# Attention and sign-FFN block on eight cores: FFN weight transposed by DMA instead of TensorE, with the begin and the early slots reordered

**Profile.** One profiled execution on the slowest core, in us unless ns is written; L12 is line 12 of the kernel. 1 busy time (PEld: TensorE's weight loads), 2 busy tenths in 40 slices (PEclk: granted clock), 3 DMA queues, 4 the chain that ended last, 5 costly groups with the idle time before them and its releaser, 6 DMA issues.

```text
span 345.9 us, 5783 instructions; the slowest of 8 cores (342.6 to 345.9 us)
## 1 busy us (share of the span) xinstructions
PE 310.4 (90%) x1872; PEld 157.3 (45%) x1872; DVE 155.9 (45%) x348; ACT 155.7 (45%) x295; POOL 71.5 (21%) x82
## 2 busy tenths in 40 slices
PE   2897999998997297999999999999999999998960
PEld 1545874444553143444444544444444444444420
DVE  4305222354665115135270836171525778755560
ACT  1204221234666425344636554646345764565450
POOL 7920039800120000000100322120121332130010
PEclk9999999999999698999999999999999999999995
DMA  5999999999599932033331563132332484441323
GB/s 154 200 194 257 170 165 167 168 172 136 65 140 118 180 65 47 16 91 63 96 97 22 164 169 63 41 106 41 122 61 76 109 175 140 112 109 45 95 121 121
DMA packets 51533, 40.24 MB, mean 116 GB/s; under 512 B 41112, under 2 KB 41136, under 8 KB 51504
## 3 DMA queue, kind: packets, MB, share of 16 engines
q0 software_dynamic: 11328, 29.89, 38.9%
q1 hardware_dynamic: 40176, 9.98, 17.7%
HBM read 34.09 MB, written 8.39 MB: 123 GB/s over the span
## 4 chain that ended last, share of the span: by engine, by line
PE 77%; DMA 10%; POOL 3%; ACT 3%; DVE 2%; issue 2%; SPq 0%; DVEq 0%; ACTq 0%; POOLq 0%
PE pb L270 24%; PE pb L361 17%; PE pb L300 14%; PE pb L339 14%; DMA row<-x 7%; PE pb L253 4%; DMA pT<-pn 4%; PE pb L325 2%; PE pb L288 2%; POOL wq_sb L813 1%; POOL row L773 1%; DVE row L642 1%; ACT junk L468 1%; DVE ssum L610 1%; ACT ao L458 1%
## 5 line engine op out<-in xcount | busy, mean ns | idle before, releaser
L361 PE MATMUL pb<-swt_sb,cT 128*128 128x512 bf16 x256 | 59.1, 387 | 1.9 <-ACT swt_sb L492 1.9
L339 PE MATMUL pb<-wo_sb,ao 128*128 128x512 bf16 x256 | 58.0, 379 | 2.8 <-ACT ao L458 2.8
L300 PE MATMUL pb<-wv_sb,xfm 128*128 128x512 bf16 x256 | 58.9, 384 | 0.0
L270 PE MATMUL pb<-xfm,wk_sb 128*128 128x512 bf16 x256 | 56.7, 379 | 0.0
L804 POOL TENSOR_TENSOR row<-row,bo_bc 128x1024 f32<-128x1024 f32 x16 | 37.3, 2350 | 73.9 <-DVE pn L630 44.1
L361 PEld LDWEIGHTS pb<-swt_sb,cT 128*128 128x128 bf16 x256 | 25.4, 100 | 33.3 <-issue 4.3
L270 PEld LDWEIGHTS pb<-xfm,wk_sb 128*128 128x128 bf16 x256 | 24.9, 98 | 29.6
L794 POOL DMA_DIRECT2D y<-row x16 | 8.8, 553 | 142.5 <-DVE row L672 142.5
L339 PEld LDWEIGHTS pb<-wo_sb,ao 128*128 128x128 bf16 x256 | 23.8, 98 | 30.3 <-issue 3.1
L300 PEld LDWEIGHTS pb<-wv_sb,xfm 128*128 128x128 bf16 x256 | 24.7, 99 | 27.2 <-issue 1.4
L421 ACT ACTIVATE k_fm<-pb,bcol 128x512 bf16<-128x512 f32 x24 | 16.6, 690 | 40.3 <-PE pb L270 40.3
(11 more groups left out here) (57 smaller groups left out, 289.8 us busy)
## 6 DMA issues: line engine op xcount, KB each, us to landing
row<-x POOLq DMA_DIRECT2D x16, 512.0 KB, 5.1
y<-row POOLq DMA_DIRECT2D x16, 512.0 KB, 3.0
wq_sb<-wq POOLq DMA_DIRECT2D x8, 256.0 KB, 13.0
wk_sb<-wk POOLq DMA_DIRECT2D x1, 2048.0 KB, 35.7
wv_sb<-wv POOLq DMA_DIRECT2D x1, 2048.0 KB, 49.0
wo_sb<-wo POOLq DMA_DIRECT2D x1, 2048.0 KB, 60.6
stg<-x POOLq DMA_DIRECT2D x8, 256.0 KB, 37.0
wst<-wf POOLq DMA_DIRECT2D x8, 256.0 KB, 35.9
```

The lines of the kernel that those rows point to most:

```text
L270: mm = e.matmul(bank[:, :], wt[:, k * D + m * 128: k * D + (m + 1) * 128], xfm[g % 2][:, k * 512:(k + 1) * 512], start=(k == 0), stop=(k = ...
L300: mm = e.matmul(bank[:, :], xfm[g % 2][:, k * 512 + j * 128: k * 512 + (j + 1) * 128], wv[:, k * D + hf * 512: k * D + (hf + 1) * 512], st ...
L339: mm = e.matmul(bank[:, :], ao[t % 2][:, k * 128:(k + 1) * 128], wo[:, k * D + hf * 512: k * D + (hf + 1) * 512], start=(k == 0), stop=(k ...
L361: mm = e.matmul(bank[:, :], cT[t % NCT][:, k * 128:(k + 1) * 128], swt[:, k * D + hf * 512: k * D + (hf + 1) * 512], start=(k == 0), stop= ...
```

**Old kernel.**

- time, median of 3: 346.11 us (345.52 to 346.64)
- profiled execution: 347.48 us; span of its slowest core 345.9 us
- busy: PE 310.4 us (90%), DVE 155.9 (45%), ACT 155.7 (45%), POOL 71.5 (21%)
- TensorE waits of the span: x for the transposes 8.8 us; probability transpose 7.5 (once); ScalarE's attention output 2.8 (three); sign 1.9 (once); wq 1.6
- DMA busy share: 1.05 to 1.08 from 20 to 80 us, 0.94 and 0.99 in 80:100 and 100:120, 0.36 in 120:140
- granted clock: 1.00 to 100 us, 0.87 in 100:120, 0.88 in 120:140, 1.00 from 140 to 300
- DMA queue 1 (SyncE's, 38 transposes): 9.98 MB, 17.7% of 16 engines' span
- wk load: issued 11.74 us, landed 35.7 us after its issue
- probability transpose of tile 3: issued 105.95 us, landed 12.47 us after its issue

**Task.**

```python
# per batch element: x [2048, 1024] f32; H = 8 heads, dk = 128, block = 64
q = x @ Wq + bq;  k = x @ Wk + bk;  v = x @ Wv + bv      # [1024, 1024] weights
scores = einsum('bnqhd,bnkhd->bhnqk', q, k) * dk ** -0.5 # within blocks of 64 rows
probs = softmax(scores)
out = einsum('bhnqk,bnkhd->bnqhd', probs, v) @ Wo + bo
x = layernorm(x + out)
x = layernorm(x + einsum('bsi,oi->bso', x, sign(W_ffn)))
```

**Change tried.** The weight pieces (loaded as bf16) get their sign in place on ScalarE, and SyncE transposes them by DMA straight into `swt`; four of the eight pieces lie in `wst`, three in `cT[1..3]`, one in `stg[0]`. TensorE's transposes of the weight, their PSUM banks and `pe_w` go. x of tiles 0 to 3 is loaded through SyncE's queue, and GpSimd starts the wq loads once x of tile 0 has landed. Q of group two begins before its last two x tiles are transposed, and Q chunks 6 and 7 of group one move behind the others. Staging loads of tiles 12 to 14 each wait for a probability transpose to have landed, and that of 15 stands behind the first store. On ScalarE the centring of tiles 0 to 2 moves into the slot after; SyncE has a written-out order for slots 0 to 2, and from slot 3 on it puts the probability transpose ahead of that of the centred rows.

```diff
@@ -23,17 +23,18 @@
 NCT = 4
+X0 = 4
 NST = 4
-NWS = 4
+NWF = 8
 V_AHEAD = 1
 S_AHEAD = 2
 F_BEHIND = 3
 Y_BEHIND = F_BEHIND + 1
 P_ON_PE = 2
+LATE_CENTER = 3
 
 QK_IN_SLOT = {3: (24, 29), 4: (29, 34), 5: (34, 40), 7: (40, 45), 8: (45, 50), 9: (50, 56)}
 QK_FIRST = 2
-W_IN_SLOT = {0: (0, 2), 1: (2, 4), 2: (4, 6), 3: (6, 8)}
 
@@ -51,16 +52,13 @@
 
-def slot_pieces(t):
-    return range(*W_IN_SLOT.get(t, (0, 0)))
-
-
 def bank_order():
 
     u = [("T", i) for i in range(8)]
-    u += [("QK", n) for n in range(8)]
-    u += [("T", i) for i in range(8, 16)]
-    u += [("Q1", i) for i in range(8)]
+    u += [("QK", n) for n in range(7)]
+    u += [("T", i) for i in range(8, 12)] + [("QK", 7)]
+    u += [("Q1", 0), ("Q1", 1)] + [("T", i) for i in range(12, 16)]
+    u += [("Q1", i) for i in range(2, 8)]
     u += [("QK", n) for n in range(8, 18)] + [("S", 0)] + [("QK", n) for n in range(18, 21)] + [("S", 1)]
@@ -75,7 +73,6 @@
         u += [("O", 2 * t), ("O", 2 * t + 1)]
-        u += [("W", i) for i in slot_pieces(t)]
         if t >= F_BEHIND:
@@ -123,7 +120,7 @@
         stg = [sb(f"stg{i}", [128, D], BF16) for i in range(NST)]
-        wst = [sb(f"wst{i}", [128, D], BF16) for i in range(NWS)]
+        wst = [sb(f"wst{i}", [128, D], BF16) for i in range(4)]
         v_tm = [sb(f"v_tm{i}", [128, D], BF16) for i in range(2)]
@@ -153,11 +150,13 @@
 
+        d_x0 = [sem(f"d_x0_{i}") for i in range(X0)]
         d_x = [sem(f"d_x{i}") for i in range(NR)]
         d_wq = [sem(f"d_wq{i}") for i in range(KC)]
         d_wk, d_wv, d_wo, d_b, d_bo = sem("d_wk"), sem("d_wv"), sem("d_wo"), sem("d_b"), sem("d_bo")
         d_stg = [sem(f"d_stg{i}") for i in range(NST)]
-        d_wst = [sem(f"d_wst{i}") for i in range(NWS)]
+        d_wf = [sem(f"d_wf{i}") for i in range(NWF)]
+        d_wT = [sem(f"d_wT{i}") for i in range(NWF)]
         d_stT = [sem(f"d_stT{i}") for i in range(NST)]
...
@@ -200,11 +199,28 @@
             return {"S": dve_sub, "V": act_v, "F": dve_z, "O": dve_r1,
-                    "W": act_sign, "P": act_p}[stage], i + 1
+                    "P": act_p}[stage], i + 1
 
         def bank_of(stage, i):
             return pb[USE[stage, i] % 8]
 
+
+        def p_landed(t):
+
+            return d_pT[t % 2], 16 * (t // 2)
+
+        def wf_buf(i):
+
+            if i < 4:
+                return wst[i]
+            return cT[i - 3] if i < 7 else stg[0]
+
+        def x_landed(t):
+
+            if t < X0:
+                return d_x0[t], 16
+            i = t % NR
+            return d_x[i], 16 * (t // NR + (0 if i < X0 else 1))
 
@@ -218,7 +234,7 @@
             def transpose_x(t):
-                e.wait_ge(d_x[t], 16)
+                e.wait_ge(*x_landed(t))
                 for hf in range(2):
@@ -230,10 +246,11 @@
                 e.wait_ge(act_t, 4)
-                e.wait_ge(dve_t, 4)
                 for k in range(KC):
+                    if k == 4:
+                        e.wait_ge(dve_t, 4)
                     e.wait_ge(d_wq[k], 16)
-                    for m in range(H):
+                    for m in range(6):
                         if k == 0:
@@ -242,19 +259,19 @@
 
-            def q1_half(half):
+            def q1(u):
+                half = u // 4
                 e.wait_ge(act_t, 4 + 2 * (half + 1))
                 e.wait_ge(dve_t, 4 + 2 * (half + 1))
-                for u in range(4 * half, 4 * half + 4):
-                    bank = take("Q1", u)
-                    for mi in range(2):
-                        m = 2 * (u % 4) + mi
-                        for k in range(KC):
-                            mm = e.matmul(bank[:, mi * 256:(mi + 1) * 256],
-                                          wq[:, k * D + m * 128: k * D + (m + 1) * 128],
-                                          xfm[1][:, k * 512 + half * 256: k * 512 + (half + 1) * 256],
-                                          start=(k == 0), stop=(k == KC - 1))
-                    mm.then_inc(pe_q1, 1)
+                bank = take("Q1", u)
+                for mi in range(2):
+                    m = 2 * (u % 4) + mi
+                    for k in range(KC):
+                        mm = e.matmul(bank[:, mi * 256:(mi + 1) * 256],
+                                      wq[:, k * D + m * 128: k * D + (m + 1) * 128],
+                                      xfm[1][:, k * 512 + half * 256: k * 512 + (half + 1) * 256],
+                                      start=(k == 0), stop=(k == KC - 1))
+                mm.then_inc(pe_q1, 1)
 
...
@@ -341,19 +358,10 @@
 
-            def wf_transpose(i):
-                if i == 0:
-                    e.wait_ge(dve_idb, 1)
-                e.wait_ge(d_wst[i % NWS], 16 * (i // NWS + 1))
-                bank = take("W", i)[:, :].bitcast(BF16)
-                for k in range(KC):
-                    mm = e.transpose(bank[:, k * 128:(k + 1) * 128],
-                                     wst[i % NWS][:, k * 128:(k + 1) * 128], ident_bf[:, :])
-                mm.then_inc(pe_w, 1)
-
             def ffn(t):
                 if t == 0:
-                    e.wait_ge(act_sign, 8)
+                    for i in range(NWF):
+                        e.wait_ge(d_wT[i], 16)
                 e.wait_ge(d_cT[t % NCT], 16 * (t // NCT + 1))
@@ -367,10 +375,16 @@
             q0()
-            for t in range(4, 8):
-                transpose_x(t)
-            for half in range(2):
-                q1_half(half)
+            qk(6)
+            transpose_x(4)
+            transpose_x(5)
+            qk(7)
+            q1(0)
+            q1(1)
+            transpose_x(6)
+            transpose_x(7)
+            for u in range(2, 8):
+                q1(u)
             for n in range(8, 18):
@@ -393,8 +407,6 @@
                 out_proj(t)
-                for i in slot_pieces(t):
-                    wf_transpose(i)
                 if t >= F_BEHIND:
@@ -488,10 +500,8 @@
             def wf_sign(i):
-                e.wait_ge(pe_w, i + 1)
-                e.activation(swt[:, :].rearrange("p (k o) -> p k o", k=KC)[:, :, i * 128:(i + 1) * 128],
-                             bank_of("W", i)[:, :].bitcast(BF16).rearrange("p (k o) -> p k o", k=KC),
-                             AF.Sign).then_inc(act_sign, 1)
+                e.wait_ge(d_wf[i], 16)
+                e.activation(wf_buf(i)[:, :], wf_buf(i)[:, :], AF.Sign).then_inc(act_sign, 1)
 
@@ -499,14 +509,15 @@
             qk_evict(4)
+            qk_evict(6)
             x_evict(4)
-            qk_evict(6)
             x_evict(5)
+            q1_evict(0)
             x_evict(6)
             x_evict(7)
-            for half in range(2):
-                q1_evict(4 * half)
-                q1_evict(4 * half + 2)
+            q1_evict(2)
+            q1_evict(4)
+            q1_evict(6)
             for n in range(8, 18, 2):
@@ -519,19 +530,33 @@
                 ao_evict(t)
+                if 0 < t <= LATE_CENTER:
+                    center(t - 1)
                 if t >= Y_BEHIND:
                     z_stats(t - Y_BEHIND)
                 if t + V_AHEAD < NT:
                     v_evict(t + V_AHEAD)
                 if t == 0:
                     p_evict(1)
+                    wf_sign(0)
+                    wf_sign(1)
+                if t == 1:
+                    wf_sign(4)
+                if t == 2:
+                    wf_sign(6)
                 for n in first:
                     qk_evict(n)
                 if t + S_AHEAD < NT:
                     exp(t + S_AHEAD)
-                for i in slot_pieces(t):
-                    wf_sign(i)
-                center(t)
+                if t == 0:
+                    wf_sign(2)
+                    wf_sign(3)
+                if t == 1:
+                    wf_sign(5)
+                if t == 2:
+                    wf_sign(7)
+                if t >= LATE_CENTER:
+                    center(t)
                 for n in rest:
@@ -544,6 +569,8 @@
                 op.then_inc(dve_set, 1)
+
+            def bias_columns():
                 e.wait_ge(d_b, 48)
...
@@ -677,17 +704,19 @@
                 x_evict(t)
+            bias_columns()
             qk_evict(1)
             qk_evict(3)
             qk_evict(5)
             x_evict(4)
+            x_evict(5)
             qk_evict(7)
-            x_evict(5)
+            q1_evict(1)
             x_evict(6)
             x_evict(7)
-            for half in range(2):
-                q1_evict(4 * half + 1)
-                q1_evict(4 * half + 3)
+            q1_evict(3)
+            q1_evict(5)
+            q1_evict(7)
             for n in range(9, 18, 2):
@@ -745,8 +774,17 @@
 
+            def wf_transpose(i):
+                e.wait_ge(act_sign, i + 1)
+                e.dma_start(
+                    bass.AP(swt, i * 128, [[KC * D, 128], [D, KC], [1, 128]]),
+                    wf_buf(i)[:, :].rearrange("p (c f) -> p c f", c=KC),
+                    transpose=True).then_inc(d_wT[i], 16)
+
             def c_transpose(t):
                 e.wait_ge(act_cen, t + 1)
```

(55 more changed lines are left out.)

**Outcome.** The edit saved 3.4% of the run time.

The changed kernel takes 334.67 us (median; 333.08 us the fastest run) against 346.11 us before: ratio 0.9655, 95% interval 0.9629 to 0.9681, so 3.2 to 3.7% faster. The profiled execution took 334.18 us, its slowest core spans 332.7 us. The forecast was 329.5 us in a range of 324 to 337. In some executions of a kernel a part of the cores runs at a lower granted clock; such executions are left out of every comparison, and from the trace of experiment 2, which is one of them, only the four cores at full clock are used (0, 1, 4 and 5).

The account below looks back on a forecast made before the run. TensorE bounds the kernel from 49 us on, except for waits in the early slots; before that the loads do. 4.2 + 7.5 + 2.9 + 1.9 + 1.6 − 3 = 15.1, with small ScalarE waits about 17 us: 329.5 us, range 324 to 337.

Parts of the forecast that it names:

- The prediction's own reason: Attention of tile 3: x of tile 12 requested only once its probability transpose has landed, which takes the 7.5 us wait away.
- all loaded earlier: Loads ahead of tile 3's probability transpose: the FFN weight is all loaded earlier, part of removing the 7.5 us wait.
- TensorE's weight transposes, 4.2 us: On TensorE's path: the 64 transposes of the FFN weight are removed, 4.2 us gained.
- The wait for the tile 3 transpose, 7.5 us: Before attention of tile 3: the longest wait in the slots, for its probability transpose, is taken away, 7.5 us.
- The clock behind it, 2.9 us: Around 120 and 134 us: sixteen matmuls took 4.65 and 5.30 us, otherwise about 3.5; 2.9 us more gained.
- The sign wait, 1.9 us, and small waits for ScalarE, up to 2: First FFN tile's wait for the sign goes, 1.9 us; small waits for ScalarE may go too, up to 2 us.
- New waiting, 3 us, for eight more transposes in SyncE's order: Eight added DMA transposes, several ahead of the probability transposes of tiles 2 to 4: 3 us of new waiting charged.
- The 13 us of extra DMA work: Transfer system, full there: eight added DMA transposes at 1.6 us each make about 13 us; only 3 us charged.
- The begin, 1.6 us: Begin: Q work fills two x waits of 2.2 us together; wk landed at 47.4, needed at 49.0, so 1.6 us.

Follow-up runs that it names:

- experiment 2: The kernel before with SyncE's order alone changed: in every slot the probability transpose goes ahead of the centred rows' transpose; 346.6 us in one usable execution.

**Why the prediction was right, and where its sum was too large.**

The kernel fell from 346.11 to 334.67 us (ratio 0.9655, 0.9629 to 0.9681); 329.5 us was forecast, in a range of 324 to 337. Direction and main mechanism were right, and the gain of 16.6 us was forecast too large by 5.

**The main cause** is that three x staging loads (and two weight loads) no longer stand ahead of the probability transpose of tile 3. Before, GpSimd issued them in the four microseconds ahead of it, the transpose took 12.5 us to land in place of its usual 3.1 (8.2 of them while SyncE was still held by its issue), and TensorE waited 5.3 to 7.5 us on every core. With nothing changed but the time of the staging loads, the kernel took 339.55 us, 2.2 of the 3.4% (0.9775, 0.9741 to 0.9810), and the wait fell from a mean of 6.4 to 0.6 us. In the changed kernel, x staging loads put early again took it back to 341.34 us, with a wait of 3.2 to 6.5 us before attention of tile 2. A second part of the change works on the same wait: SyncE now sends the probability transpose ahead of the transpose of the centred rows. With that alone put into the kernel before, the wait fell from 6.4 to 3.2 us on the mean of four cores; the staging loads alone already took nearly all of it. Times from issue to landing of the probability transposes on the slowest core (min/median/max), before, changed, changed with early staging, and behind them the transpose of tile 3 before, as SyncE issued it:

```profile
DMA to landing us min/median/max: 3.0/3.1/12.5
```

```profile
DMA to landing us min/median/max: 3.2/3.2/5.9
```

```profile
DMA to landing us min/median/max: 3.2/3.3/9.9
```

```profile
105.95 8.23 SPq L743 DMA_TRANSPOSE pT<-pn  x1
```

The medians agree; the largest times differ. Those of 12.5 and 9.9 us are the transposes of tile 3 before and of tile 2 with early staging, each the one with bulk loads issued around it. The Trainium skill says (DMA: Bandwidth & Descriptors, "SWDGE vs HWDGE vs iDMA") that what GpSimd issues and what SyncE issues goes into different queues of the same DMA engines, which take turns between them. The trace agrees as to the queues, and shows that a queue of its own didn't keep the transpose from taking four times as long; that the engines take turns no run here shows. Nor does one show what in the DMA engines makes the transpose late.

The prediction's own reason, that x of tile 12 is requested only once the transpose of tile 3 has landed, holds but isn't what kept the loads away in the changed kernel: they waited longer, until 116.8 to 120.8 us, for the transpose of the weight piece that lies in their buffer. And one weight piece was still requested at 95.5 us, so "all loaded earlier" was not quite so.

The terms of the prediction, one by one:

- **TensorE's weight transposes, 4.2 us.** The busy time was right, the price too high. Sixteen of them push the next instruction back by 0.9 us (in the kernel with only the staging loads moved they start at 90.18 us and the next attention follows at 91.08), so four times that, 3.6 us. The 4.2 us count overlapping ends.
- **The wait for the tile 3 transpose, 7.5 us.** It fell to at most 0.4 us. But 7.5 was that of the slowest core, which was also the largest of eight; the mean was 6.4.
- **The clock behind it, 2.9 us.** Before, the granted clock was 0.87 between 100 and 120 us and 0.88 between 120 and 140 on that core; in the changed kernel 1.00 in both. The second of the two stretches (5.30 us for sixteen matmuls, first FFN tile) was on that core only, and it doesn't belong to the wait of 7.5 us: the clock had been back at 1.00 from 124 to 134 us, and fell to 0.67 behind the wait of 1.9 us for the sign. The first, behind attention of tile 3, took 4.65 us there and 5.0 to 6.2 on the other cores instead of 3.6 (on two of them 15 matmuls are on record instead of 16). The changed kernel gives a part of this back: on two cores the run behind attention of tile 2 took 4.7 and 5.1 us. The term comes to about 2 us on the mean.
- **The sign wait, 1.9 us, and small waits for ScalarE, up to 2.** The first went whole. Of the second 1.5 us went (2.8 to 1.3), and new waits of 0.5 us came on the mean of the cores: 0.2 for x transposes and 0.3 for an eviction of V.
- **New waiting, 3 us, for eight more transposes in SyncE's order.** Rightly sized, and in a place that was named, though in one only: before attention of tile 2 the seven cores that wait for the probability transpose wait 0.7 to 3.3 us, before that of tile 3 at most 0.4. Without the eight weight transposes (the FFN then multiplied by ones) these waits were at most 0.9 us, attention of tile 4 began 2.6 us earlier (3.1 counted from that of tile 0), and the kernel took 332.78 us. The transposes thus give 3.6 us of TensorE back and cost 2.6 to 3.1, a bare gain beside the sign wait that went with them. The 13 us of extra DMA work would have been a poor measure of the price: TensorE saw 3.1 us of it at most.
- **The begin, 1.6 us.** This is the step that failed. It counted all that the first matmul with wk could move up, from 49.0 us to where wk had landed, 47.4. On the mean of the cores that matmul came 0.4 us earlier (48.5 against 48.9), and in the changed kernel even that doesn't carry through. With wq issued without waiting for x it came 1.8 us later, and attention of tile 3 began at 108.9 us all the same: TensorE only waited less for the probability transpose of tile 2. Putting x of tiles 0 to 3 back on GpSimd's queue gave 335.73 us, the same within the intervals. A page of the Trainium skill (DMA: Bandwidth & Descriptors, "Issuing engines are not separate DMA queues") has all issuing engines share the same 16 DMA engines, so that another issuer brings no bandwidth; the traces agree, with the first wk matmul at 48.5 and 48.8 us.

On means of the cores: 3.6 + 6.3 (tile 3) + about 2 (clock) + 1.9 + 1.5 − 0.5 − 1.9 (tile 2) = 12.9 us, against 13.0 us by which the time from the start of attention of tile 0 to that of tile 4 fell (60.3 to 47.3 us). Behind that both kernels take the same 201.2 us. So some 3 of the 5 us lie in the terms. The rest lies in what they were taken from: the two profiled executions differ by 13.3 us, the medians by 11.4, because the profiled execution of before was 1.4 us above its median and that of after 0.5 below.

What stays open: what the order on SyncE adds once the staging loads have moved, and how much of the small ScalarE gain is the later centring and how much the signs taken out of its busy spots; none of them was run alone. The 4.9 us between the kernel with the staging loads moved alone (339.55 us) and the changed one (334.67) are thus worked out from traces, not split by runs.

**What to carry to other kernels.**

Here a short transfer that an engine waits for landed late with bulk loads issued in the few microseconds around it, though they went through another queue. Look in the trace for the one transfer whose landing time is far above its median, see what was issued in the microseconds before it, and try those loads behind its landing. Before pricing an earlier start, ask what next event has a time of its own; here moving the begin by 1.8 us moved only the length of a later wait for a transpose. And sum with the means of all cores: the slowest core of the profile had the largest of the waits, 7.5 us against a mean of 6.4, and 1.7 us of lowered clock in the first FFN tile that no other core had.

**What was not expected of the hardware.**

A SyncE transpose whose issue takes 1.2 us in quiet stretches held SyncE for 8.2 us behind the bulk loads (and for 3.8 us with only two loads ahead), so the x transpose behind it went out at 114.32 us only; with the transposes' order turned round, the centred rows' transpose behind it was held for 6.5 us instead. And the kernel before, the changed one and five variants of them, whose attention of tile 4 began anywhere from 126.9 to 142.8 us, needed the same 201.2 us from attention of tile 4 to the end, on the mean of their cores.
